# Trainium2, a transformer layer on 8 cores: evenly spaced first scores, and five copies out of PSUM moved from ScalarE to VectorE

## The chip, the cores and the metric

The kernel runs on 8 cores of one Trainium2 chip, two batch elements of 16 on each, with no traffic between cores. The metric is the device time of the slowest core in microseconds (us). Engines: PE is TensorE, PEld its weight load, DVE VectorE, ACT ScalarE, POOL GpSimd, SP SyncE.

## The reference

```python
# per batch element: T=512, E=128, H=16 heads of D=8
q, k, v = split(x @ Wqkv + bqkv);  q, k = rope(q), rope(k)
w = softmax(causal(q @ k.T * D**-0.5));  x1 = layernorm(x + (w @ v) @ Wproj + bproj)
# x1 goes to 16 experts of width 64 (top 4 out of the best 2 of 4 groups) and a shared one
c = gate weights (zero for experts not taken)
y = sum_e c_e * ((silu(x1 @ w1_e) * (x1 @ w3_e)) @ w2_e) + shared(x1);  out = layernorm(x1 + y)
```

## The kernel before

Each core holds two batch elements (b = 0, 1) of four groups of four heads: eight groups j = 0 to 7. For each group there are two passes over the scores. The **first pass** (`score_first` on PE, `reduce_first` on DVE) has ten units for each group: PE writes a unit into one of two PSUM banks `psA`, DVE takes the row maximum into `mx`. Units 0 to 3 have 512 columns, 4 to 7 have 384 and 128, 8 and 9 have 256 twice. POOL splits the maxima in three bf16 parts (`split_max`), PE turns them (item `m`), ACT copies them, and two DMAs put them into rows of `qs`, so that the **second pass** (`score_second` on PE, five units for each group) gives scores less their maximum. ACT takes the exponential, POOL applies the causal mask, and PE multiplies with the values (`weigh`, four parts, into the one bank `psO`). The weighted values are copied to `ot` in SBUF, PE turns them (item `ta`), and DVE divides by the row sum (`divide`) into `o`.

The order is written out by hand. A slot (j, u) is one second-pass unit u = 0 to 4 of group j. In a slot PE issues the second unit, one first unit, `weigh(j - 1, u)`, the rest of the slot's first units, and then the slot's item. `FIRST_ENDS` gives how many first units (of 80) are issued by the end of each slot, from slot (-2, 0) on. `ITEM_AT_SLOT` places PE work that goes through the bank `psM`: `m`, `ta`, `tb` (turns o), `tc` (projection; then DVE's `residual` writes r), `td` (turns x1), `te` (router logits), `ct` (turns the gate weights). Each item waits until the one before it has been read from `psM`, so PE, which runs its instructions in order, stops at an item whose input is late. `SIDE_AT_SLOT` places DVE's layer norm (`norm1`, 15 steps from the statistics to x1) and router (`start`, `groups`, `experts`, ending in c at L1347) of b = 0. Behind the slots come chunks n = 0 to 18 of the expert product. In chunk 0 PE issues, in this order, item `ta` of group 6, item `ct`, and the four parts of `weigh` of group 7; chunk 1 begins with `ta` of group 7. `copy_ot(j)` (L795) stands on ACT in slot (j + 1, 3), for group 7 in chunk 0. `copy_x1t(0)` (L803, L804) makes two copies of the turned x1 on ACT in slot (6, 4); `te` and the first expert product need them. The next group's `weigh` overwrites `psO` and so waits for `copy_ot` too.

Of the kernel before, what the change touches and what calls it, by code (L numbers as in the profile page):

```python
# [38 lines left out]
NG = B * G  # L39
# [22 lines left out]

A_UNITS = 10
UNITS = 5
FIRST_ENDS = [
    2, 4, 5, 5, 8,
    10, 12, 15, 16, 18,
    20, 23, 25, 26, 29,
    32, 34, 35, 36, 38,
    40, 42, 45, 47, 50,  # L70
    53, 54, 55, 57, 60,
    63, 64, 65, 67, 69,
    72, 75, 78, 80, 80,
    80, 80, 80, 80, 80,
    80, 80, 80, 80, 80,
]
MAX_AHEAD = 2


# [33 lines left out]
class Chain:  # L113
# [17 lines left out]
    (-1, 2): ("m", 0),  # L131
    (0, 1): ("m", 1),
    (1, 1): ("m", 2),
    (2, 1): ("ta", 0),
    (2, 2): ("m", 3),
    (3, 0): ("ta", 1),
    (3, 2): ("m", 4),
    (4, 0): ("ta", 2),
    (4, 1): ("m", 5),
    (5, 0): ("ta", 3),  # L140
    (5, 1): ("tb", 0),
    (5, 2): ("m", 6),
    (5, 3): ("tc", 0),
    (6, 0): ("ta", 4),
    (6, 1): ("m", 7),
# [17 lines left out]


FIRST_HIDDEN_AT = (7, 4)


def item_no(name, n):
# [39 lines left out]
def hidden_user(n):  # L208
# [14 lines left out]


SIDE_AT_SLOT = {
    (5, 3): [("norm1", 0, 0, 4)],
    (5, 4): [("norm1", 0, 4, 5)],
    (6, 0): [("norm1", 0, 5, 6)],
    (6, 2): [("norm1", 0, 6, 11)],
    (6, 3): [("norm1", 0, 11, 15)],  # L230
    (7, 0): [("start", 0, 0, 1)],
    (7, 2): [("start", 0, 1, 4), ("groups", 0, 0, 5), ("experts", 0, 0, 4)],
# [46 lines left out]
def layer_kernel(nc, x, xt_in, wqk_in, wv_in, bqkv, wproj, bproj, gwt_in, w1_in, w3_in, w2_in, consts, out):  # L279
    with ExitStack() as ctx:  # L280
# [47 lines left out]
        ot = sb("ot", [P, T])  # L328
# [107 lines left out]
        causal_done = sem("causal_done")  # L436
        pv_done = sem("pv_done")
        ot_copied = sem("ot_copied")
        item_full = sem("item_full")
        item_free = sem("item_free")  # L440
        gpsimd_own = sem("gpsimd_own")
# [52 lines left out]
        def rope_cosines(b, side):  # L494

            return OPENING_BANK[0]["k"] if (b, side) == (0, 1) else rope_cos[:, side, :]

        def split_add(engine, ops, b, side):
            engine.wait_ge(rope_ready[side], 2 * (b + 1))
# [258 lines left out]
        def _(act):  # L758
# [75 lines left out]
            def take_item(name, n):  # L834
                if name == "m":
                    copy_mrows(n)
                elif name == "tb":
                    copy_ot2(n)
                elif name == "td":
                    copy_x1t(n)  # L840
                elif name == "te":
                    exp_logits(n)
                elif name == "ct":
                    copy_ct(n)
# [6 lines left out]
            for j in range(NG):  # L851
                for u in range(UNITS):
                    act.wait_ge(b_scored, UNITS * j + u + 1)
                    if j >= 2:
                        act.wait_ge(pv_done, j - 1)
                    nc.scalar.activation(probs[:, j % 2, u, :], psB[(UNITS * j + u) % 2][:, :], ACT.Exp,  # L856
                                         scale=SCALE).then_inc(exp_done, 1)
                    if (j, u) in HIGH_WEIGHTS_AT:
                        n = HIGH_WEIGHTS_AT[j, u]
                        act.wait_ge(raw_loaded, 16 * 2)  # L860
                        nc.scalar.copy(high[n][:, :], raw[n]).then_inc(weights_high, 1)
                    if u == 3 and j:
                        copy_ot(j - 1)
                    take_item(*ITEM_AT_SLOT.get((j, u), ("", 0)))

# [7 lines left out]
            for n in range(LAST_STEP + 1):  # L873
                for one in ITEM_AT_CHUNK.get(n, ()):
                    take_item(*one)
                if n == 0:

                    act.wait_ge(weights_low, 2)
                if n < NCHUNKS:
                    silu(n)  # L880
                if n == 0:
                    copy_ot(NG - 1)
            normalise(0)
            normalise(1)

# [1 line left out]
        def _(pe):  # L887
# [24 lines left out]
            def item(name, n):  # L912

                no = item_no(name, n)
                if no > 1:
                    pe.wait_ge(item_free, no - 1)
                else:
                    pe.wait_ge(v_ready, 1)
                if name == "m":
                    if n == 0:  # L920
                        pe.wait_ge(identb_ready, 1)
                    pe.wait_ge(mparts_ready, n + 1)
                    last = nc.tensor.transpose(psM[:, :].bitcast(BF16)[0:SPLIT * HG * TT, 0:P],  # L923
                                               mparts[:, :, :, :, :].rearrange("p i s a t -> p (i s a t)"), identb[:, :])
                elif name == "ta":
                    pe.wait_ge(ot_copied, n + 1)
                    last = transposes([ot[:, P * t:P * t + P] for t in range(TT)])
                elif name == "tb":
                    last = transposes([o[:, t, :] for t in range(TT)])
                elif name == "tc":  # L930
                    pe.wait_ge(weights_loaded, 16 * WEIGHT_LOADS)
                    last = tiles_product(psM, ot2, wp[:, :], P)
                elif name == "td":
                    pe.wait_ge(x1_ready, n + 1)
                    last = transposes([x1[:, t, :] for t in range(TT)])
                elif name == "te":
                    last = tiles_product(psM, x1t[n], gwt[:, :], NEXP)
                elif name == "ct":
                    pe.wait_ge(c_ready, n + 1)
                    for t in range(TT):  # L940
                        if n == 0:
                            last = nc.tensor.transpose(psM[0:NEXP, P * t:P * t + P], c[:, t, :], identf[:, :])
                        else:
                            both = c_parts[:, t, :, :].rearrange("p s e -> p (s e)").bitcast(F32)
                            last = nc.tensor.transpose(psM[0:PICK_ROWS, P * t:P * t + P], both, identf[:, :])
                elif name == "ty":
                    pe.wait_ge(yt_ready, 1)
                    last = transposes([yt[:, P * t:P * t + P] for t in range(TT)])
                last.then_inc(item_full, 1)
# [73 lines left out]
            def weigh(j, part):  # L1023

                kt = (0, 1, 3, 2)[part]
                if part == 0:
                    pe.wait_ge(v_ready, j // G + 1)
                    if j:
                        pe.wait_ge(ot_copied, j)
                for h in range(HG):  # L1030
                    if part < 2 and h % 2 == 0:
                        pe.wait_ge(causal_done, UNITS * j + h + part + 1)
                    if part == 3 and h == 0:
                        pe.wait_ge(causal_done, UNITS * (j + 1))
                    unit, at = ((h // 2 * 2 + (kt > 0), T * (h % 2) + (0, 0, 0, 384)[kt]) if kt != 2 else (HG, T * (h % 2) + 256 * (h // 2)))
                    last = nc.tensor.matmul(psO[32 * h:32 * h + VCOLS, P * kt:T], v[j // G][:, kt, HG * (j % G) + h, :],  # L1036
                                            probs[:, j % 2, unit, at:at + T - P * kt], start=(part == 0), stop=(part == 3))
                if part == 3:
                    last.then_inc(pv_done, 1)
# [41 lines left out]
            def down(m):  # L1081
                b, at = m // NC1, columns(m)
                first, last = m % NC1 == 0, m % NC1 == NC1 - 1
                if is_shared(m):
                    pe.wait_ge(sh_ready, m + 1)
                else:
                    pe.wait_ge(a_ready[m in WEIGHT_ON_VECTOR], weighted_before(m) + 1)
                if first and b == 0:
                    pe.wait_ge(ot_copied, NG)
                elif first:  # L1090
                    pe.wait_ge(yt_ready, b)
                nc.tensor.matmul(psO[:, :], w2s[:, at], hidden_values(m), start=first, stop=last).then_inc(y_added, 1)  # L1092
# [34 lines left out]
        def _(dve):  # L1127
# [88 lines left out]
            def residual(b):  # L1216
                dve.wait_ge(item_full, item_no("tc", b))
                dve.wait_ge(xb_ready, b + 1)
                nc.vector.tensor_tensor(r[:, :, :], pmt(psM[:, :]), xb[b][:, :, :], ALU.add).then_inc(item_free, 1)

            def less_max(b):
                dve.wait_ge(item_full, item_no("te", b))
# [156 lines left out]
            for j in range(-MAX_AHEAD, NG):  # L1379
                for u in range(UNITS):  # L1380
                    for n in first_units(j, u):
                        reduce_first(*divmod(n, A_UNITS))
                    name, n = ITEM_AT_SLOT.get((j, u), (None, None))
                    if name == "ta":
                        divide(n)
                    elif name == "tc":
                        residual(n)
                    elif name == "te":
                        less_max(n)
# [9 lines left out]
            for n in range(LAST_STEP + 1):  # L1399
                for work in SIDE_AT_CHUNK.get((n, 0), ()):  # L1400
                    side_work(*work)
                if n < NCHUNKS:
                    gated(n)
                for m in WEIGHT_AT.get(n, ()):
# [59 lines left out]
```

## Time and profile before

| what | us |
|---|---|
| median of the 3 runs (lowest, highest) | 173.89 (173.51, 174.08) |
| profiled execution, its own time | 170.21 |
| its slowest core (5), first to last instruction | 168.3 |
| spans of cores 0 to 7 | 164.9, 165.5, 163.2, 166.8, 166.2, 168.3, 167.8, 165.0 |
| mean granted clock of cores 0 to 7 | 0.945, 0.924, 0.955, 0.934, 0.934, 0.923, 0.922, 0.956 |

The profiled execution is 3.7 us shorter than the median of the timed runs. It shows where the time lies and its differences carry over; its level does not. A granted clock of 1.00 is 2.4 GHz, 0.50 is 1.2 GHz. Unless another core is named, everything below is core 5. Group j's slots are found in the trace by their five exponentials: (3, 0) to (3, 4) at 61.2 to 69.9 us, group 4 at 69.9 to 79.2, group 5 at 79.2 to 90.4, group 6 at 90.4 to 97.7, group 7 at 97.7 to 104.4.

### The profile page before, as it was taken

Reading aid. Unit: us, or ns where it says so; the run is one execution under the profiler, and the core shown is the slowest. Engines: PE = TensorE matmul, PEld = TensorE weight load, DVE = VectorE, ACT = ScalarE, POOL = GpSimd, SP = SyncE. Lnnn points to the kernel's source line nnn. Section 1 sums busy time; section 2 is a strip of 40 time slices with the busy share of each in tenths; the row PEclk is TensorE's granted clock in tenths of the full one; section 3 lists DMA queues with packets and bytes.
Section 4 is the critical chain, followed back from the end, with each engine's and each line's share of the span. In section 5 each row is a group of like instructions: output and inputs, shape, how many; then the busy total and the mean of one; then the engine's idle time right before and its main releaser. Section 6 shows DMA issues by size and latency. Waiting matters only on the chain.

```text
span 168.3 us, 2677 instructions; the slowest of 8 cores (163.2 to 168.3 us)
## 1 busy us (share of the span) xinstructions
PE 142.2 (84%) x840; PEld 66.3 (39%) x840; DVE 124.8 (74%) x466; ACT 76.9 (46%) x108; POOL 69.2 (41%) x134
## 2 busy tenths in 40 slices
PE   7678595999999979798999698699977999999910
PEld 2456121123132323133333244287645666555200
DVE  4489699987698999959999728239947966555482
ACT  2324200446278876639376977642247232122301
POOL 8633613653324497828735555005329300004200
PEclk9999999555599999879999999999999999999985
DMA  5937740243501541000000000049800000000012
GB/s 142 227 76 219 224 121 0 61 133 94 189 3 15 152 129 47 7 0 3 0 5 4 3 4 0 8 104 240 161 0 0 0 2 0 0 0 4 6 56 62
DMA packets 9686, 10.52 MB, mean 62 GB/s; under 512 B 1548, under 2 KB 7564, under 8 KB 9660
## 3 DMA queue, kind: packets, MB, share of 16 engines
q1 hardware_dynamic: 8520, 9.49, 21.7%
q10 hardware_dynamic: 1152, 0.85, 2.1%
q8 instruction: 7, 0.11, 0.3%
q14 instruction: 7, 0.06, 0.2%
HBM read 6.54 MB, written 0.56 MB: 42 GB/s over the span
## 4 chain that ended last, share of the span: by engine, by line
PE 50%; DVE 36%; issue 5%; ACT 3%; ACTq 2%; DMA 1%; POOL 1%; SPq 0%; DVEq 0%; POOLq 0%
DVE psA L1199 12%; PE psO L1092 8%; PE psA L993 7%; PE psO L1036 7%; PE psB L1018 4%; PE psM L896 3%; PE psB L890 3%; PE psB L892 3%; PE psB L891 2%; PE psM L901 2%; DVE psB L1199 2%; PE psA L890 2%; DVE mx L1199 2%; PE psB L1105 2%; PE psA L892 2%
## 5 line engine op out<-in xcount | busy, mean ns | idle before, releaser
L1199 DVE CUSTOM_DVE_ANT_0 psA<-psA,mask 128x384 f32<-128x384 f32 (+2 forms) x112 | 51.9, 520 | 8.2 <-PE psA L993 8.1
L856 ACT ACTIVATE probs<-psB 128x1024 f32<-128x1024 f32 x40 | 40.5, 1028 | 17.7 <-PE psB L1018 17.3
L682 POOL TENSOR_SCALAR_AFFINE_SELECT probs<-probs 128x256 f32<-128x256 f32 (+1 forms) x56 | 23.6, 439 | 24.8 <-ACT probs L856 24.8
L993 PE MATMUL psA<-kz,qs 64*128 64x384 bf16 (+2 forms) x112 | 28.4, 341 | 6.0 <-DVE mx L1199 3.9
L1036 PE MATMUL psO<-probs,v 128*9 128x512 f32 (+3 forms) x256 | 24.2, 459 | 0.0
L1018 PE MATMUL psB<-qs,kz 64*128 64x128 bf16 (+3 forms) x128 | 19.7, 333 | 0.4 <-DMA qs<-mrows 0.3
L993 PEld LDWEIGHTS psA<-kz,qs 64*128 64x128 bf16 x112 | 8.1, 98 | 29.1 <-DVE mx L1199 23.6
L1092 PE MATMUL psO<-scratch,w2s 128*128 128x512 f32 x34 | 17.4, 607 | 1.0 <-DVE scratch L596 1.0
L1199 DVE DVE_READ_ACCUMULATOR2_ANT mx<- 128x1 f32 x128 | 17.8, 139 | 0.0
L871 ACT ACTIVATE scratch<-psB 128x512 f32<-128x512 f32 x11 | 6.6, 600 | 14.9 <-PE psB L892 14.8
L557 POOL TENSOR_TENSOR small<-small 128x4 f32<-128x4 f32 x3 | 0.6, 199 | 20.4 <-DVE small L547 20.3
L1018 PEld LDWEIGHTS psB<-qs,kz 64*128 64x128 bf16 x128 | 5.9, 98 | 7.6 <-issue 4.2
L871 ACT ACTIVATE scratch<-psA 128x512 f32<-128x512 f32 x7 | 4.2, 598 | 9.9 <-PE psA L892 9.7
L954 PE MATMUL psO<-noughts 128*128 128x512 bf16 x20 | 8.5, 474 | 0.0
L1092 PEld LDWEIGHTS psO<-scratch,w2s 128*128 128x128 f32 x34 | 5.9, 188 | 5.3 <-DVE scratch L596 2.5
L832 ACT COPY mrows<-psM 48x128 bf16<-48x128 bf16 x8 | 2.1, 258 | 12.3 <-PE psM L923 12.2
L1199 DVE CUSTOM_DVE_ANT_0 psB<-psB,mask 128x512 f32<-128x512 f32 (+3 forms) x16 | 7.4, 528 | 0.0
L1036 PEld LDWEIGHTS psO<-probs,v 128*9 128x9 f32 x256 | 4.1, 89 | 7.9 <-issue 7.4
L890 PE MATMUL psB<-xh,w1h 128*128 128x512 f32 x11 | 6.8, 615 | 0.0
L694 POOL CAST mparts<-mx 128x16 bf16<-128x16 f32 x8 | 1.6, 195 | 11.7 <-DVE mx L1199 11.7
L896 PE MATMUL psM<-identf,ot 128*128 128x128 f32 x32 | 5.6, 302 | 0.9 <-ACT ot L795 0.9
L1397 DVE TENSOR_TENSOR qs<-scratch,psB 128x512 f32<-128x512 f32 x5 | 3.3, 686 | 3.2 <-PE psB L892 3.2
(175 smaller groups left out, 259.4 us busy)
## 6 DMA issues: line engine op xcount, KB each, us to landing
qs<-parts SPq DMA_DIRECT2D x12, 128.0 KB
probs<-bounce_c SPq DMA_DIRECT2D x2, 640.0 KB, 9.9
kz<-parts SPq DMA_DIRECT2D x9, 128.0 KB
scratch<-in_w SPq DMA_DIRECT2D x2, 576.0 KB, 5.8
w2s<-in_w SPq DMA_DIRECT2D x1, 576.0 KB, 4.5
xt<-in_xt SPq DMA_DIRECT2D x2, 256.0 KB, 5.3
xb<-in_x SPq DMA_DIRECT2D x2, 256.0 KB, 6.3
probs<-bounce_c SPq DMA_DIRECT2D x2, 256.0 KB, 5.6
```

The lines of the kernel that those rows point to most:

```text
L682: return nc.gpsimd.affine_select(out=ap, in_=ap, compare_op=ALU.is_ge, fill=0.0, base=0, pattern=[[0, heads], [1, P]], channel_multiplier=-1)
L856: nc.scalar.activation(probs[:, j % 2, u, :], psB[(UNITS * j + u) % 2][:, :], ACT.Exp, scale=SCALE).then_inc(exp_done, 1)
L871: nc.scalar.activation(s[n % S_BUFS], hidden_bank(n, 0), ACT.Silu).then_inc(silu_ready, 1)
L890: nc.tensor.matmul(dst, weights_h, right_h, start=start, stop=False)
L892: return nc.tensor.matmul(dst, weights_l, right_h, start=False, stop=stop)
L896: last = nc.tensor.transpose(bank[:, P * t:P * t + P], source[t], identf[:, :])
L954: nc.tensor.matmul(bank, noughts[:, 0:P], noughts[:, :], start=True, stop=True)
L993: last = nc.tensor.matmul(first_bank(n)[:, col:col + width], qs[b][half(h), g, h // 2, P * qt:P * qt + P], kz[b][half(h), g, h // 2, 0:width],
L1018: last = nc.tensor.matmul(psB[n % 2][:, col:col + T - P * kt], kz[b][half(h), g, h // 2, P * kt:P * kt + P], qs[b][half(h), g, h // 2, P * ...
L1036: last = nc.tensor.matmul(psO[32 * h:32 * h + VCOLS, P * kt:T], v[j // G][:, kt, HG * (j % G) + h, :], probs[:, j % 2, unit, at:at + T - P ...
L1092: nc.tensor.matmul(psO[:, :], w2s[:, at], hidden_values(m), start=first, stop=last).then_inc(y_added, 1)
L1199: last = nc.vector.tensor_tensor_reduce(out=scores_at, in0=scores_at, in1=mask[:, T - width:T], scale=1.0, scalar=MASKED, op0=ALU.add, op1 ...
```

## The change

`FIRST_ENDS` becomes a formula from slot (0, 0) on: two first units in every slot. The number of first units issued by the end of the five slots of each group:

| group | before | after |
|---|---|---|
| 0 | 20 23 25 26 29 | 20 22 24 26 28 |
| 1 | 32 34 35 36 38 | 30 32 34 36 38 |
| 2 | 40 42 45 47 50 | 40 42 44 46 48 |
| 3 | 53 54 55 57 60 | 50 52 54 56 58 |
| 4 | 63 64 65 67 69 | 60 62 64 66 68 |
| 5 | 72 75 78 80 80 | 70 72 74 76 78 |
| 6 | 80 80 80 80 80 | 80 80 80 80 80 |

Items and side work that go with it move by a slot. Three of the eight copies to `ot` (groups 5, 6, 7) and the two copies of the turned x1 of b = 0 go from ACT to DVE, at the same slots; a second semaphore `ot_moved` counts the moved ones.

```diff
-FIRST_ENDS = [ 2, 4, 5, 5, 8, 10, 12, 15, 16, 18, 20, 23, ... ]
+FIRST_ENDS = [2, 4, 5, 5, 8, 10, 12, 15, 16, 18] + [min(A_UNITS * (j + 2) + 2 * u, A_UNITS * 8) for j in range(8) for u in range(UNITS)]
 MAX_AHEAD = 2
...
-    (2, 1): ("ta", 0),
-    (2, 2): ("m", 3),
+    (2, 0): ("ta", 0),
+    (2, 1): ("m", 3),
     (3, 0): ("ta", 1),
-    (3, 2): ("m", 4),
+    (3, 1): ("m", 4),
...
-    (5, 1): ("tb", 0),
-    (5, 2): ("m", 6),
+    (5, 1): ("m", 6),
+    (5, 2): ("tb", 0),
     (5, 3): ("tc", 0),
...
+MOVED_FROM = 5
...
-    (5, 3): [("norm1", 0, 0, 4)],
-    (5, 4): [("norm1", 0, 4, 5)],
-    (6, 0): [("norm1", 0, 5, 6)],
-    (6, 2): [("norm1", 0, 6, 11)],
+    (6, 0): [("norm1", 0, 0, 5)],
+    (6, 1): [("norm1", 0, 5, 8)],
+    (6, 2): [("norm1", 0, 8, 11)],
     (6, 3): [("norm1", 0, 11, 15)],
...
+        def wait_ot(engine, n):
+            if n > MOVED_FROM:
+                engine.wait_ge(ot_moved, n - MOVED_FROM)
+            else:
+                engine.wait_ge(ot_copied, n)
...
-                elif name == "td":
+                elif name == "td" and n == 1:
                     copy_x1t(n)
...
-                    if u == 3 and j:
+                    if u == 3 and 0 <= j - 1 < MOVED_FROM:
                         copy_ot(j - 1)
...
-                if n == 0:
-                    copy_ot(NG - 1)
...
+            def move_ot(j):
+                dve.wait_ge(pv_done, j + 1)
+                dve.wait_ge(item_full, item_no("ta", j - 1))
+                nc.vector.tensor_copy(ot[:, :], psO[:, :]).then_inc(ot_moved, 1)
+
+            def move_x1t(b):
+                dve.wait_ge(item_full, item_no("td", b))
+                nc.vector.tensor_copy(xh[b][:, :], psM[:, :])
+                nc.vector.tensor_copy(x1t[b][:, :], psM[:, :]).then_inc(item_free, 1)
...
+                    if u == 3 and j - 1 >= MOVED_FROM:
+                        move_ot(j - 1)
                     name, n = ITEM_AT_SLOT.get((j, u), (None, None))
                     if name == "ta":
                         divide(n)
+                    elif name == "td":
+                        move_x1t(n)
...
             for n in range(LAST_STEP + 1):
                 for work in SIDE_AT_CHUNK.get((n, 0), ()):
                     side_work(*work)
+                if n == 0:
+                    move_ot(NG - 1)
                 if n < NCHUNKS:
                     gated(n)
```

## Rows read from the trace of the kernel before

**Rows 1.** The page: granted clock in 40 slices of the span, in tenths.
```profile
...
PEclk9999999555599999879999999999999999999985
...
```

**Rows 2.** Windows on core 5, one group of heads each; columns named first.
```profile
core 5: us, PE busy (x) PEld busy (x) DVE busy (x) ACT busy (x) POOL busy (x), PEclk, DMA share, GB/s
...
61.20:69.90 8.70, 7.62 (x69) 2.65 (x69) 8.09 (x37) 5.59 (x9) 7.49 (x14) 1.00 0.23 73
...
90.40:97.70 7.30, 5.79 (x65) 1.94 (x57) 5.06 (x26) 6.54 (x10) 4.37 (x12) 1.00 0.01 2
...
```

**Rows 3.** PE timeline, core 5, slot (3,0): start us, us, instruction.
```profile
...
61.67 1.05 PE L1036 MATMUL psO<-probs,v 128*9 128x512 f32 x8
...
```

**Rows 4.** DVE timeline, core 5, the same columns.
```profile
...
75.84 0.57 DVE L1199 CUSTOM_DVE_ANT_0 psA<-psA,mask 128x384 f32<-128x384 f32 x1 [0.71 <-PE psA L993]
...
83.44 0.70 DVE L1199 CUSTOM_DVE_ANT_0 psA<-psA,mask 128x512 f32<-128x512 f32 x1
...
89.19 0.69 DVE L1219 TENSOR_TENSOR r<-psM,xb 128x512 f32<-128x512 f32 x1 [0.15 <-PE psM L901]
...
104.95 0.23 DVE L1347 SCALAR_TENSOR_TENSOR c<-marked,scores 128x64 f32<-128x64 f32 x1
105.10 0.24 DVE L1209 RECIPROCAL rden<-psM 128x16 f32<-128x16 f32 x1
105.38 0.29 DVE L1211 TENSOR_TENSOR o<-psM,rden 128x128 f32<-128x128 f32 x1
...
```

**Rows 5.** Waits from 54 to 90 us, core 5, then core 4: us, times, longest.
```profile
...
DVE psA L1199 <- PE psA L993: 2.9, 6, 1.2
...
DVE psA L1199 <- PE psA L993: 1.5, 6, 0.4
...
```

**Rows 6.** Chain that ended last, core 5: start us, us, what.
```profile
...
94.64 1.32 DVE x L1259 x4
...
98.02 1.00 PE psM L901 x8
...
160.10 0.45 PE psA L1123 x2
...
```

**Rows 7.** ACT timeline, core 5.
```profile
...
97.24 0.59 ACT L804 COPY x1t<-psM 128x512 f32<-128x512 f32 x1
...
108.75 0.58 ACT L795 COPY ot<-psO 128x512 f32<-128x512 f32 x1
...
```

**Rows 8.** PE timeline, core 5, at the wait for x1 and behind the second pass.
```profile
...
96.09 0.63 PE L896 MATMUL psM<-identf,x 128*128 128x128 f32 x4 [1.50 <-DVE x L1259]
...
103.98 0.60 PE L896 MATMUL psM<-identf,ot 128*128 128x128 f32 x4
105.72 0.60 PE L942 MATMUL psM<-identf,c 128*16 128x128 f32 x4 [1.15 <-DVE o L1211]
106.26 2.34 PE L1036 MATMUL psO<-probs,v 128*9 128x512 f32 x32
109.47 0.63 PE L896 MATMUL psM<-identf,ot 128*128 128x128 f32 x4 [0.87 <-ACT ot L795]
...
```

**Rows 9.** Windows of PE alone, core 5; the column behind busy is the granted clock.
```profile
28.00:29.00 1.00, 0.00 (x0) 1.00 0.00 0
...
30.00:31.00 1.00, 1.00 (x5) 0.50 0.00 0
...
162.00:163.00 1.00, 0.00 (x0) 0.86 0.00 0
```

**Rows 10.** Line L1259 (x1) on core 4, then on core 6: first and last start.
```profile
...
L1259 DVE TENSOR_SCALAR x<-r,mv,small x8: 339/343/437, 92.6 to 121.0; 128x128 f32<-128x128 f32 x8
...
L1259 DVE TENSOR_SCALAR x<-r,mv,small x8: 340/343/437, 94.0 to 122.6; 128x128 f32<-128x128 f32 x8
...
```

**Rows 11.** Line L1347 (the router's last step) on core 2, then on core 5.
```profile
...
L1347 DVE SCALAR_TENSOR_TENSOR c<-marked,scores x2: 225/228/230, 100.8 to 130.7; 128x64 f32<-128x64 f32 x2
...
L1347 DVE SCALAR_TENSOR_TENSOR c<-marked,scores x2: 224/228/231, 104.9 to 135.8; 128x64 f32<-128x64 f32 x2
...
```

More of the change, by code:

```diff
@@ L64 @@
 UNITS = 5
[L65 to L76, printed above, removed]
+FIRST_ENDS = [2, 4, 5, 5, 8, 10, 12, 15, 16, 18] + [min(A_UNITS * (j + 2) + 2 * u, A_UNITS * 8) for j in range(8) for u in range(UNITS)]
 MAX_AHEAD = 2
@@ L438, in layer_kernel @@
         ot_copied = sem("ot_copied")
+        ot_moved = sem("ot_moved")
         item_full = sem("item_full")
@@ L925, in item @@
                 elif name == "ta":
-                    pe.wait_ge(ot_copied, n + 1)
+                    wait_ot(pe, n + 1)
                     last = transposes([ot[:, P * t:P * t + P] for t in range(TT)])
@@ L1028, in weigh @@
                     if j:
-                        pe.wait_ge(ot_copied, j)
+                        wait_ot(pe, j)
                 for h in range(HG):
@@ L1088, in down @@
                 if first and b == 0:
-                    pe.wait_ge(ot_copied, NG)
+                    wait_ot(pe, NG)
                 elif first:
```

## The prediction, on record before the changed kernel ran

> **What bounds the kernel now.** I read the page's strip of the granted clock first, then the windows by group, the waits, the chain that ended last, and last the timelines of the engines around the moved instructions. The strip shows where PE runs at 1.2 GHz: from about 30 to 46 us on this core, and again around 70 us [rows 1]. In the windows by group the reader is to see that the middle groups belong to DVE: group 3 takes 8.7 us, with DVE busy for 8.1 and PE, overlaps included, for 7.6 [rows 2]. The waits say how much DVE could still gain there: from 54 to 90 us it waited for a first unit for 1.5 us in all on core 4, and for 2.9 on core 5, where the second fall of the clock makes one wait of 1.2 [rows 5]. So the first pass runs at DVE's pace, nearly without holes.
>
> From 89 us on there are no first units left, and still DVE sets the end. The chain goes through the residual, the layer norm and x1 (the last step begins at 94.64 and ends at 95.96), the router logits on PE at 98.02, and the router to c at 104.95 [rows 4, 6]. PE waits 1.50 us for x1, and 1.15 us for the divide that ends at 105.67, before it can turn the gate weights at 105.72 [rows 4, 8]. Whatever is put on DVE between 89 and 105.7 us, ahead of x1 or of that divide, is put on the path. Behind c all follows at a fixed distance: on core 2, c starts at 100.8 in a span of 163.2, on core 5 at 104.9 in 168.3, that is 62.4 and 63.4 us to the end [rows 11]. Two cores 4.1 us apart at c are 5.1 apart at the end; nothing takes a delay back.
>
> **The pacing.** The change calls it a lead of one group instead of two. The table of ends says otherwise: `MAX_AHEAD` stays 2, in slot (j, 1) the first units of group j + 2 still begin, and the lead shrinks by 0 to 4 units of 80, most at slots (5, 2) and (5, 3). What changes is the spacing, 2 in each slot for 3, 1, 1, 2, 3, and the last first unit comes in slot (6, 0) instead of (5, 3). DVE's work stays the same to the unit. It can gain only its waits, at most 1.5 us and 2.9 where the clock falls [rows 5]. Walking one group, with 0.65 us for a 512-column unit and 0.88 for one of 384 and 128 (the rows' 0.70, and 0.57 with a shorter one behind it, overlap by some 0.05) [rows 4], DVE now misses about 0.3 us in a group, at the unit behind part 1 of `weigh`, where PE needs some 0.8 us (three quarters of part 0's 1.05, as it has three quarters of its columns) and 0.3 for the unit itself, and DVE only 0.65; before it was the unit behind part 0 [rows 3]. But in group 5 items `tb` and `tc` now stand between first units, and the same walk gives 0.5 us more of waits there, as `residual` is late for the units behind it. I take 0, with the bounds -1.5 and +0.7. The maxima's split on POOL moves a slot earlier and has its ten units complete one slot before PE asks for them; cover gone, it costs PE some 0.4 us at group 7's item `m`, in time that PE has (below). The earlier `ta` of group 0 waits for nothing new.
>
> **Copy of group 5 in slot (6, 3).** No row shows a DVE copy out of PSUM. Bounds: 0.57 (384 columns, bank in and out) and 0.69 (512 columns, PSUM plus SBUF, `residual`) [rows 4]; I take 0.65, near the second, as it has the same source and width. It stands ahead of norm1's steps 11 to 14, so x1 is late by it, and all of DVE's queue behind. `weigh` of group 5 is done in PE time before that, so no wait is added. +0.65 (0.57 to 0.69). The residual itself goes ahead of four first units; its 0.69 is only moved.
> The Trainium skill (VectorE: DVE Perf Modes, "The TRN2 errata") puts a PSUM to SBUF copy on VectorE at 120 cycles plus one per element at 0.96 GHz, by estimate 0.66 us at 512. By that the copies together would cost 0.03 us more than I take; no row shows it.
>
> **The two copies of x1 turned.** On ACT they start at 96.76 and the second ends at 97.83; PE is through with `weigh` of slot (7, 0) at 98.01 and starts the logits at 98.02 [rows 6, 7]. Two DVE copies end at about 96.76 + 1.30 = 98.06, so PE starts some 0.15 late. +0.15 (0 to 0.25). DVE has nothing else then. That ACT has 1.1 us less to do is worth nothing, as no chain here goes through its exponentials.
>
> **Copy of group 6 in slot (7, 3), the large term.** Before, ACT made it in time for PE to turn it at 103.98, while DVE was in the router, and DVE divided right behind c, 105.10 to 105.67 [rows 4, 8]. Now DVE's in-order queue has all of the router, slot (7, 2), ahead of the copy. PE stands at item `ta` of group 6, first in chunk 0, and behind it in PE's queue are `ct`, the four parts of the last `weigh`, `ta` of group 7 and all of the expert product. Counted from c's end at 105.18: copy 0.65, 105.83; hand-over 0.13 (as from ACT's copy, end 109.33, to PE at 109.47 [rows 7, 8]), 105.96; transposes 0.63, 106.59; hand-over and divide 0.62, 107.21; `ct` at 107.25 instead of 105.72. +1.5 (1.3 to 1.6). ScalarE's copy of c, the table load and silu(0) are late by the same.
>
> **Copy of group 7 in chunk 0.** From the end of `weigh` (106.26 + 2.34 = 108.60) PE waited 0.87 us for ACT's copy, which stood behind silu [rows 7, 8]. On DVE it is 0.07 + 0.65 + 0.13 = 0.85. Nothing; gated(0) stands behind it for 0.5 us, and PE asks for that only with hidden product 3.
>
> Serial sum: 0 + 0.65 + 0.15 + 1.5 + 0 = +2.3 us.
>
> **The clock.** PE now waits longer for x1. Before, it had 94.59 - 89.19 = 5.4 us of work between the projection and its stop at x1's item [rows 4, 8]. Of this some 2.2 (`weigh` part 0 with 1.05, an item `ta` with 0.60, two second units at some 0.3) [rows 3, 8] now come before or right at the last first unit; from that unit's start to the stop PE has 0.3 + 0.6 + 3.2 = 4.1. DVE needs about 1.1 from there to finish that unit, then 95.96 - 89.88 = 6.1 as before from the residual's end to x1's, and the copy's 0.65 [rows 4, 6]. So PE idles about 3.7 us where it idled 1.50 [rows 8]. What idle time did to the clock: after a gap with no matmul from 28 to 29 us the granted clock was at 0.50 by 30 [rows 9], and at the end, with the last matmul over at 160.55, it was falling before 163 [rows 6, 9]. The gap of 1.50 us at 94.6 left it at 1.00. 3.7 us is beyond all of these, so I expect a fall near x1's item. Its price: cores 4 and 6 differ in x1's first start by 94.0 - 92.6 = 1.4 us [rows 10], and core 6 is, with core 5, one of the two whose clock fell at 70 us. +1.4 (0.8 to 2.0).
> The Trainium skill (TensorE: Matmul & The Clock Gate, "HAM oscillation — how this bites in real kernels") says that waits between bursts of matmuls put the array back to half clock, so that each burst begins slow; it speaks against this change, and rows 9 agree. By it the sum is 3.7, without it 2.3.
>
> **The time.** 170.21 + 2.3 + 1.4 = 173.9 for an execution like the profiled one. That one is 3.7 us under the median of the runs, so the difference is put on the median: 173.89 + 3.7 = 177.6, about +2%.
>
> **The rivals.**
> Serial only: the clock holds, or the fall near x1 comes but the one at 70 us goes, since PE's work in the groups is spread more evenly. Then 173.89 + 2.3 = 176.2. For it: six cores of eight have no fall at 70, so for them there is nothing to win; against: 3.7 us idle.
> Two falls: around `ta` of group 6 PE idles 2.0 us and again 0.6 for the divide, before 1.15 in all [rows 8]. A second fall stretches the last `weigh` and what follows by 1.4: 173.89 + 5.1 = 179.0.
> Faster, the other side: even spacing frees DVE of all its waits, -1.5, and takes away the fall at 70 on the slowest core, -1.4, and PE's clock holds at x1: 2.3 - 2.9 = -0.6, 173.3. It decides only if the pacing brings more than 2.3. For it speaks that the slowest cores are those with that fall; against, that it needs all of DVE's waits, and my walk leaves 0.3 a group.
> No difference: the late `ta` of group 6 is made good behind c, for instance where `weigh` waits for bounced gate weights anyway. 173.9. Against it: the fixed 62.4 to 63.4 us from c to the end [rows 11].
>
> **Chances.** Forecast 0.42 (own range 176.8 to 178.4), serial only 0.30, two falls 0.12, no difference 0.07, faster 0.09. The range 175.0 to 179.4 reaches over the serial sum less half a us of each bound and over the second fall; it leaves out the last two and the tails. A measurement of this kernel tells about 0.3% (0.5 us) from no change. Faster by more than that 0.09, within it 0.08, slower 0.83.
>
> **What would show it.** In the changed profile: DVE's waits for first units between 54 and 90 us near 1.5; a DVE copy line of 0.65 us, five times; PE's item before x1 idle for 3 us or more, with windows at 0.50 behind it; `ta` of group 6 on PE after c instead of before, and `ct` 2.1 us from c's end instead of 0.5. It would be wrong if first units leave DVE gaps of more than 2 us (then slower still), if c comes more than 1.5 us earlier than before on cores with an unchanged opening, or if the distance from `ct` to the end shrinks.

## The result, and the profile after

The median of ten runs goes from 173.79 to 175.5 us. The ratio of the kernels is 1.0303, with a 95% interval of 1.0267 to 1.0338: slower. It is larger than that of the medians because it leaves out the runs over 1.5% above their kernel's fastest, among them before's many runs in which one to four single cores end at 171 to 173 us with a mean clock of 0.88 to 0.90; below, "undisturbed" runs are those with no core under a mean clock of 0.85, so single late cores stay in. The profiled executions are 170.21 us before and 174.84 after, +4.63; their slowest cores 168.3 and 173.1, +4.8.

The page of the changed kernel, core 7, its slowest: span, busy time, granted clock in 40 slices.

```profile
span 173.1 us, 2677 instructions; the slowest of 8 cores (170.5 to 173.1 us)
...
PE 143.6 (83%) x840; PEld 66.4 (38%) x840; DVE 126.8 (73%) x471; ACT 74.9 (43%) x103; POOL 69.5 (40%) x134
...
PEclk9999998556999999999998559789999999999995
...
```

Against [rows 1] the half-speed stretch at 70 us is gone and two new ones stand behind the middle, at about 95 to 104 us and between 108 and 117. The waits of 54 to 90 us (us, times, longest), alike on all eight cores:

```profile
...
DVE psA L1194 <- PE psA L988: 2.3, 9, 0.4
...
```

That is 2.3 us where the cores of before without a fall had 1.5 [rows 5]. The PE timeline of the stretch (start us, us, instruction, idle time before it):

```profile
...
89.71 0.22 PE L918 MATMUL psM<-identb,mparts 128*48 128x128 bf16 x1 [0.50 <-POOL mparts L697]
...
95.15 1.09 PE L891 MATMUL psM<-identf,x 128*128 128x128 f32 x4 [3.38 <-DVE x L1264]
...
96.71 1.90 PE L1031 MATMUL psO<-probs,v 128*9 128x512 f32 x8
98.54 1.89 PE L896 MATMUL psM<-gwt,x1t 128*128 128x16 f32 x8
...
108.44 0.63 PE L891 MATMUL psM<-identf,ot 128*128 128x128 f32 x4 [1.38 <-DVE ot L1219]
109.75 0.60 PE L937 MATMUL psM<-identf,c 128*16 128x128 f32 x4 [0.68 <-DVE o L1206]
110.28 4.03 PE L1031 MATMUL psO<-probs,v 128*9 128x512 f32 x32
115.22 0.63 PE L891 MATMUL psM<-identf,ot 128*128 128x128 f32 x4 [0.91 <-DVE ot L1219]
...
```

PE waits 0.50 us for the split maxima of group 7 and 3.38 for x1, against 1.50 [rows 8]. The transposes that follow take 1.09 us where they took 0.63, `weigh` part 0 takes 1.90 and the logits 1.89. Then `ta` of group 6 comes at 108.44 after an idle 1.38, `ct` at 109.75 after another 0.68, and the last `weigh` takes 4.03 us, where it took 2.34 [rows 8]. The DVE timeline of the same core:

```profile
...
92.12 0.69 DVE L1219 COPY ot<-psO 128x512 f32<-128x512 f32 x1
...
96.28 0.69 DVE L1223 CAST xh<-psM 128x512 fp32r<-128x512 f32 x1 [1.27 <-PE psM L891]
96.89 0.68 DVE L1224 COPY x1t<-psM 128x512 f32<-128x512 f32 x1
...
107.47 0.23 DVE L1352 SCALAR_TENSOR_TENSOR c<-marked,scores 128x64 f32<-128x64 f32 x1
107.61 0.69 DVE L1219 COPY ot<-psO 128x512 f32<-128x512 f32 x1
109.11 0.26 DVE L1204 RECIPROCAL rden<-psM 128x16 f32<-128x16 f32 x1 [0.81 <-PE psM L891]
...
114.38 0.69 DVE L1219 COPY ot<-psO 128x512 f32<-128x512 f32 x1 [4.69 <-PE psO L1031]
...
```

Three copies of `ot` and the two of x1 are here, 0.69 us each and 0.61 from one start to the next. c starts at 107.47 and is done at 107.70; the copy of group 6 stands right behind it. Windows of PE alone, in which the second number is the busy time and the one behind the count the granted clock:

```profile
...
90.00:92.00 2.00, 1.78 (x26) 1.00 0.01 3
92.00:94.00 2.00, 0.00 (x0) 0.88 0.01 3
94.00:96.00 2.00, 0.85 (x4) 0.50 0.00 0
...
102.00:104.00 2.00, 2.00 (x18) 0.56 0.00 0
...
108.00:110.00 2.00, 0.88 (x7) 1.00 0.00 0
110.00:112.00 2.00, 2.00 (x16) 0.65 0.05 11
112.00:114.00 2.00, 2.00 (x24) 0.50 0.02 5
114.00:116.00 2.00, 1.09 (x14) 1.00 0.57 150
...
```

On core 7 the clock fell while PE stood idle (its last matmul before had started at 91.39) and stayed at 1.2 GHz, with PE busy from 95.15 on, to about 103.8. It fell again at 110.6, behind the two short waits, and was back by 114. On cores 3, 4 and 6 the first fall came only after the wait: x1's transposes still took 0.63 us there, and the clock was at 0.50 from about 96 us on. So PE can be at work again when the clock falls.

Where the 4.8 us come from, slowest core against slowest core (5 before, 7 after), read from starts and ends in the timelines:

| stretch | before | after | difference |
|---|---|---|---|
| start to x1's end | 95.94 | 95.01 | -0.93 |
| x1's end to c's end | 9.24 | 12.69 | +3.45 |
| c's end to `ct` | 0.54 | 2.05 | +1.51 |
| `ct` to `ta` of group 7 | 3.75 | 5.47 | +1.72 |
| `ta` of group 7 to the last matmul | 51.40 | 50.45 | -0.95 |

The first row is negative as core 5 of before had the fall at 70 us. The last row is no effect that this study explains: both kernels have cores with 50.5 us there and others with up to 51.5. Median core against median core x1 ends 1.14 us later (93.91, 95.05), and the last matmul 6.25 us later (158.41, 164.66).

### The profile page after: what moved, and what is told of

The parts are those of the page before. It is cut to its first block, busy times and chain, and to the rows that moved or that the text cites. A ratio compares the mean times of both kernels' runs of the same rounds, so it can differ in the third digit from the quotient of the medians.

```text
span 173.1 us, 2677 instructions; the slowest of 8 cores (170.5 to 173.1 us)
## 1 busy us (share of the span) xinstructions
PE 143.6 (83%) x840; PEld 66.4 (38%) x840; DVE 126.8 (73%) x471; ACT 74.9 (43%) x103; POOL 69.5 (40%) x134
## 4 chain that ended last, share of the span: by engine, by line
PE 52%; DVE 35%; issue 5%; DMA 4%; POOL 1%; ACT 1%; ACTq 0%; DVEq 0%; POOLq 0%
DVE psA L1194 12%; PE psO L1031 10%; PE psO L1087 8%; PE psA L988 7%; PE psM L891 5%; DMA wqk<-in_wqk 4%; PE psB L1013 4%; PE psM L896 3%; DVE psB L1194 2%; PE psB L887 2%; PE psB L885 2%; PE psB L886 2%; PE psO L949 2%; DVE mx L1194 2%; PE psB L1100 2%
## 5 line engine op out<-in xcount | busy, mean ns | idle before, releaser
L988 PE MATMUL psA<-kz,qs 64*128 64x384 bf16 (+3 forms) x112 | 28.7, 330 | 5.2 <-DVE mx L1194 3.4
L1031 PE MATMUL psO<-probs,v 128*9 128x512 f32 (+3 forms) x256 | 25.8, 490 | 0.0
L1013 PE MATMUL psB<-qs,kz 64*128 64x128 bf16 (+3 forms) x128 | 21.6, 334 | 0.0
L988 PEld LDWEIGHTS psA<-kz,qs 64*128 64x128 bf16 x112 | 7.5, 97 | 27.9 <-DVE mx L1194 21.1
L1013 PEld LDWEIGHTS psB<-qs,kz 64*128 64x128 bf16 x128 | 6.7, 98 | 5.4 <-issue 2.4
L684 POOL TENSOR_TENSOR xl<-x1t,xh 128x512 fp32r<-128x512 f32 x2 | 2.5, 1266 | 9.2 <-ACT x1t L801 5.4
```

The lines of the kernel that those rows point to most:

```text
L988: last = nc.tensor.matmul(first_bank(n)[:, col:col + width], qs[b][half(h), g, h // 2, P * qt:P * qt + P], kz[b][half(h), g, h // 2, 0:width],
L1013: last = nc.tensor.matmul(psB[n % 2][:, col:col + T - P * kt], kz[b][half(h), g, h // 2, P * kt:P * kt + P], qs[b][half(h), g, h // 2, P * ...
```

## The experiments

What stood open: which of the two halves of the change, spacing or copies, lets PE's clock fall at x1; whether PE's own idle time is the cause; and why the kernel before has late single cores. The table gives for every run its profile's eight cores: PE's idle time before x1's item, the length of the stretches named above, the median end of the last matmul, and the undisturbed timed runs. Cores with a fall in the first pass are counted over 54 to 88 us.

| kernel | idle before x1's item | x1 to c (cores over 9.4) | c to `ct` | `ct` to `ta` 7 | last matmul | falls in first pass | timed |
|---|---|---|---|---|---|---|---|
| before | 1.50 | 9.24 (0 of 8) | 0.54 | 3.75 | 158.4 | 2 of 8 | 169.0 to 170.5 in 6, 172.8 to 175.0 in 19 |
| changed | 3.38 | 10.6 to 12.7 (8) | 2.05 | 5.47 on 5 cores | 164.7 | 0 | 174.4 to 176.0 in 7, 177.2, 177.4 |
| spacing only | 2.90 | 10.8 to 13.1 (6) | 0.55 | 3.75 | 162.7 | 0 | 172.8 to 173.4 |
| copies only | 2.90, 3.06 | 10.7 to 12.3 (8) | 2.05 | 5.42 to 5.47 on 6 | 164.9 | 3 | 175.5 to 176.3 in 3, 179.1 |
| group 5's copy only | 2.90 to 3.06 | 10.8 to 12.3 (8) | 0.55 | 3.75 | 162.7 | 1 | 173.2, 178.0 |
| changed, group 6's copy on ScalarE | 3.38 | 10.8 to 13.1 (8) | 0.55 | 3.78 | 163.1 | 0 | 173.8 to 175.9 |
| changed, wait for x1 filled | 0.25 | 9.38 (0) | 2.05 | 5.06 to 5.48 on 5 | 162.0 | 1 | 172.1, 174.0 |
| changed, all waits filled | 0.25 | 9.38 (0) | 2.05 | 3.78 | 161.0 | 0 | 170.6, 171.9 |
| spacing only, a third filled | 1.94 | 9.2 to 12.4 (5) | 0.55 | 3.75 | 160.8 | 0 | 172.2 to 173.0 |
| spacing only, filled | 0.21 | 9.23 (0) | 0.54 | 3.75 | 159.3 | 0 | 169.1 to 170.1 |
| same, opening filled too | 0.21 | 9.23 (0) | 0.55 | 3.75 | 159.2 | 0 | 170.0, 170.3 |
| before, wait for x1 filled | 0.00 | 9.23 (0) | 0.55 | 3.75 | 159.3 | 3 | 169.6, 173.8, 174.1 |

(On one to three cores each of four runs, c to `ct` was 1.4 to 1.5 us instead of 0.55, with PE still at 1.2 GHz there.)

**Spacing alone.** All copies stay on ScalarE.

```diff
 # the changed kernel, with
...
+MOVED = ()            # no copy of ot on VectorE
...
-                elif name == "td" and n == 1:
+                elif name == "td":
                     copy_x1t(n)
```

> The kernel before with the new spacing of first units, its items and its norm1 steps; all eight copies to ot and both copies of the turned x1 stay on ScalarE. Theory (the spacing lets PE run ahead, so it idles at x1's item and its clock falls; the copies are a separate cost): PE idles about 2.8 us before x1's item on every core, the clock falls there, and from x1's end to c's end it takes 10.5 to 12.5 us instead of 9.24; c to the gate weights' transposes stays 0.54 us, no second fall. Time 1.5 to 3.5 us over the kernel before's undisturbed runs. Rival (the clock falls only because copies on VectorE make x1 later): x1 to c stays at 9.2 to 9.5 us and the time is within 0.8 us of before.

PE idles 2.90 us on every core, and six of eight fall, where the theory had all eight. PE timelines of two cores of the one execution, first core 4, then core 5; the same wait, and only on core 4 half the clock:

```profile
...
95.14 1.08 PE L892 MATMUL psM<-identf,x 128*128 128x128 f32 x4 [2.90 <-DVE x L1265]
...
98.52 1.89 PE L897 MATMUL psM<-gwt,x1t 128*128 128x16 f32 x8
...
```

```profile
...
94.90 0.63 PE L892 MATMUL psM<-identf,x 128*128 128x128 f32 x4 [2.90 <-DVE x L1265]
...
96.76 1.07 PE L897 MATMUL psM<-gwt,x1t 128*128 128x16 f32 x8
...
104.53 0.60 PE L938 MATMUL psM<-identf,c 128*16 128x128 f32 x4 [1.15 <-DVE o L1207]
...
```

Spacing alone makes PE run ahead and costs 1.5 to 3.9 us on the cores that fall. The rival is out. The timed runs, 172.8 to 173.4, lie about 3 us over before's best and at or under most of before's, which points at something that the spacing takes away (below).

**Copies alone,** with the old spacing.

```diff
 # the kernel before's FIRST_ENDS, items and norm1 steps, and
+MOVED = (5, 6, 7)     # copies of ot on VectorE, and move_x1t
```

> The kernel before with the five copies on VectorE and the old spacing. Theory: x1 is 0.6 us late, PE idles some 2.1 us before its item, which is near the border, so the clock falls there on some cores or none; c to the gate weights' transposes takes 2.05 us instead of 0.54; a fall of the clock behind it on about half the cores (weigh of group 7 up to 1.7 us longer). Time 2.3 to 4 us over before. Rival (copies cause all of it): the x1 to c stretch is 10.5 to 12.5 us on all cores as in the changed kernel, and the time is the changed kernel's, 4.6 us over.

The theory missed here, and the rival's numbers came: not 2.1 but 2.90 to 3.06 us of idle time, falls on all eight cores, and the changed kernel's time. But spacing alone has its falls too, so either half of the change is enough. The copy costs more than itself in the old order.

**Group 5's copy alone,** to see why.

```diff
+MOVED = (5,)          # old spacing, x1's copies on ScalarE
```

> The kernel before with one copy moved to VectorE, that of group 5. It splits the copies' part of x1's delay. Theory: x1's end is 8.4 us behind the last reduced unit instead of 6.95 (the copy 0.61, the rest VectorE's wait for weigh of group 5, which the old spacing has PE reach no sooner), PE idles 2.9 us for x1, and the clock falls there on most cores, x1 to c 10.7 to 13.1 us. c to the gate weights' transposes 0.55, no second fall. Rival (the copies of the turned x1 and of group 6 are needed for the fall at x1): 9.24 us on 6 or more cores.

The same 2.90 to 3.06 us and falls on all eight cores; c to `ct` is as before on five of them. One line of the DVE timeline, core 4, tells the rest:

```profile
...
89.52 0.69 DVE L1232 COPY ot<-psO 128x512 f32<-128x512 f32 x1 [0.42 <-PE psO L1044]
...
```

VectorE waits 0.42 us for `weigh` of group 5, then copies 0.61. x1's end is 8.3 to 8.5 us behind the last reduced unit where it was 6.9 to 7.0. The rest, 0.4 to 0.5, stands behind the copy: there three small steps and x1's four take 2.56 us on this core, and 2.00 on core 4 of before. Why they are longer isn't shown.

**Group 6's copy back on ScalarE,** the rest as changed.

```diff
-MOVED_FROM = 5
+MOVED = (5, 7)        # 6 is copied by ScalarE in slot (7, 3), as before
```

> The changed kernel with one copy, that of group 6, back on ScalarE. Theory: ta of group 6 goes back ahead of c, c to the gate weights' transposes is 0.54 us again, and with PE's idle time there short the second fall goes too, so weigh of group 7 is 2.3 us on all cores. Time 1.5 to 3.2 us below the changed kernel. x1 to c is as in the changed kernel, 10.6 to 12.7 us. Rival (the copy is hidden and only the clock costs): within 0.5 us of the changed kernel.

PE timeline of core 2:

```profile
...
107.34 0.60 PE L890 MATMUL psM<-identf,ot 128*128 128x128 f32 x4
109.01 0.60 PE L936 MATMUL psM<-identf,c 128*16 128x128 f32 x4 [1.07 <-DVE o L1205]
109.54 2.34 PE L1030 MATMUL psO<-probs,v 128*9 128x512 f32 x32
112.79 0.63 PE L890 MATMUL psM<-identf,ot 128*128 128x128 f32 x4 [0.90 <-DVE ot L1218]
...
```

`ta` of group 6 is ahead of c again and the last `weigh` takes 2.34 us on all cores. The large serial term, 1.5 us, and the second fall, 1.7, are this one copy's. The last matmul is 1.6 us earlier on the median core, though five of its eight cores, at 13.0 to 13.1 us from x1 to c, stayed at half clock for longer than any did in the changed kernel's profile. The timed runs, 173.8, 174.1 and 175.9 us, are less than the expected 1.5 us below the changed kernel's (174.97, the median of its seven from 174.4 to 176.0): the time's forecast missed, the stretches' came.

**The wait for x1 filled,** nothing else changed.

```diff
+                    if (j, u) == (6, 4):
+                        keep_warm(psA[0][:, :], 14)      # 14 matmuls of zeros
                     if u == UNITS - 1 and (j, u) in ITEM_AT_SLOT:
```

> The changed kernel with 14 matmuls of zeros (about 3 us) on PE in slot (6, 4), into a PSUM bank that nothing uses then, in the time that it waits for x1. Nothing else is taken out or moved. Theory (the longer stretch from x1 to c is the clock's): granted clock 1.00 on all cores from x1's item on, x1's end to c's end back to 9.3 to 9.5 us from 10.6 to 12.7, time 1.5 to 3 us below the changed kernel. Rival (it is not PE's own idle time that lowers the clock, or zeros do not count): no change, or slower by what the filling delays x1's item.

PE timeline of core 2 (one record of the 14 is missing):

```profile
...
91.82 2.97 PE L949 MATMUL psA<-noughts 128*128 128x512 bf16 x13 [0.16 <-issue]
95.04 0.63 PE L891 MATMUL psM<-identf,x 128*128 128x128 f32 x4 [0.25 <-DVE x L1266]
...
97.05 1.06 PE L896 MATMUL psM<-gwt,x1t 128*128 128x16 f32 x8
...
105.02 0.63 PE L891 MATMUL psM<-identf,ot 128*128 128x128 f32 x4 [1.77 <-DVE ot L1221]
...
106.86 4.03 PE L1031 MATMUL psO<-probs,v 128*9 128x512 f32 x32
...
```

x1's transposes take 0.63 us again, the logits 1.06, and x1 to c is 9.38 us on all eight cores. It is PE's idle time that the fall at x1 hangs on. The 9.38 instead of 9.24 is the price of the two x1 copies on VectorE, 0.14. Behind c nothing is filled, and the last `weigh` still takes 4.03.

**All waits filled.**

```diff
+                if n == 0:
+                    pe.wait_ge(exp_done, UNITS * NG - 1)    # the zeros go into a bank of psB
                 for one in ITEM_AT_CHUNK.get(n, ()):
+                    if n < 2:
+                        keep_warm(psB[0][:, 0:T], {("ta", 6): 5, ("ct", 0): 2, ("ta", 7): 3}[one])
                     item(*one)
```

> The changed kernel with its wait for x1 filled by 14 matmuls of zeros on PE, and besides with 5, 2 and 3 of them ahead of the transposes of group 6, of the gate weights, and of group 7 in chunks 0 and 1. Theory (the fall behind c comes from PE's idle time around the moved copy of group 6): granted clock 1.00 on all cores from x1 to the end of the last weigh, so gate weights' transposes to those of group 7 take 3.75 to 3.85 us on all cores, where only the first wait filled gave 5.1 to 5.5 on five of eight; c to the gate weights' transposes stays 2.05, as the fills only take idle time. Time 1 to 1.7 us below the kernel with one wait filled. Rival (the second fall follows from the load of the weigh itself or from the die): still 5.1 to 5.5 us on about half the cores.

```profile
...
105.62 0.63 PE L891 MATMUL psM<-identf,ot 128*128 128x128 f32 x4 [0.68 <-DVE ot L1225]
...
106.92 0.60 PE L937 MATMUL psM<-identf,c 128*16 128x128 f32 x4 [0.24 <-DVE o L1212]
107.46 2.34 PE L1031 MATMUL psO<-probs,v 128*9 128x512 f32 x32
...
```

The PE timeline of core 2: the last `weigh` is back to 2.34 us, on all eight cores. c to `ct` stays 2.05. The run fills all three waits behind c at once, so it doesn't tell which of them the second fall needs. With no fall left the changed kernel's last matmul on the median core is 2.6 us behind before's: 1.5 for group 6's copy, 1.1 at x1's end, 0.14 for x1's copies (medians, so they don't add up to the tenth). That is the serial part of the change, measured; 2.3 was forecast.

**Spacing alone, with the wait filled, whole and by a third.** The spacing-only kernel with `keep_warm` of 12 and of 4 in slot (6, 4).

> The new spacing with all copies on ScalarE, and 12 matmuls of zeros in PE's wait for x1. Theory: no fall of the clock at x1 and none at 70 us, x1 to c 9.24 us, c to the gate weights' transposes 0.55, to group 7's 3.75. Last matmul on the median core at 158.8 to 159.4 us, 0.4 to 1 us behind the kernel before's undisturbed 158.4, because x1 is late by the 0.8 us that the spacing alone showed; on the slowest core not behind it, as the fall at 70 us is gone. Timed 170 to 172 us, below both kernels' medians. Rival (the spacing costs more than the clock's falls): no better than 173 us.

> The new spacing alone, all copies on ScalarE, with only 4 matmuls of zeros in the wait for x1, so that 2.0 us of PE's 2.9 stay idle. With 1.5 us idle no core of the kernel before fell, with 2.9 six of eight did. Theory (the idle time decides by its length): falls on 0 to 4 of 8 cores, x1 to c 9.24 us on the others. Rival (any wait longer than before's is enough): 6 to 8 cores with 10.7 to 13.1 us.

With the whole wait filled no core falls between 50 us and the end; granted clock of core 3, its slowest:

```profile
...
PEclk9999999555799999999999999999999999999995
...
```

Timed 169.1 to 170.1 us in four runs, where before's runs beside it gave 170.3, 174.0, 174.2 and 174.7. So it is some 5 us under the changed kernel. Against the kernel before it gains nothing where before is at its best (169.0 to 170.5 in 6 of 25 runs; on the median core the last matmul is even 0.9 us later); it gains only against before's runs with late single cores.

With a third filled, 1.94 us of idle time is left and five cores of eight fall, one more than the theory allowed and one fewer than the rival. PE timelines of core 5, then of core 4; on core 5 the clock falls only during `weigh`, at about 96.3 us:

```profile
...
94.88 0.63 PE L892 MATMUL psM<-identf,x 128*128 128x128 f32 x4 [1.94 <-DVE x L1267]
...
95.76 1.42 PE L1032 MATMUL psO<-probs,v 128*9 128x512 f32 x8
97.11 1.89 PE L897 MATMUL psM<-gwt,x1t 128*128 128x16 f32 x8
...
```

```profile
...
94.49 0.63 PE L892 MATMUL psM<-identf,x 128*128 128x128 f32 x4 [1.94 <-DVE x L1267]
...
96.35 1.07 PE L897 MATMUL psM<-gwt,x1t 128*128 128x16 f32 x8
...
```

In the profiles 1.50 us before x1 gave a fall on none of eight cores, 1.94 on five, 2.90 on six of eight with the new spacing, 2.90 to 3.06 on all sixteen with the old, 3.38 on all sixteen. The length counts, but not alone: with the same 2.90 us the clock held on two cores.

**The opening filled too.** Seven matmuls of zeros ahead of the first turned maxima.

> As the one before, and 7 matmuls of zeros (1.5 us) ahead of the first turned maxima, where PE idles 1.6 us at 27.5 us and its clock then falls for 6 to 16 us in every run so far. Theory (it is that gap that lowers the clock): the fall moves back or goes, the last first unit is reduced 0.5 to 3 us earlier. Rival (the stretch is too thin in work for the array as a whole, the gap alone does not decide): the fall stays, its length differs from core to core as before, no gain.

Inconclusive for the time: the fall starts at 32 to 35 us instead of 29 to 31 on the eight cores and ends at 41 to 45 where it ended at 41 to 44; four cores have one more at 20 to 29 us, where two had it. x1's end on the median core is 0.3 us earlier, and the timed runs are 170.0 and 170.3. The fall moves and doesn't go, which is nearer to the rival.

**The kernel before with its wait filled.**

> The kernel before as it is (old spacing, all copies on ScalarE), with 6 matmuls of zeros (1.3 us) in its 1.5 us wait for x1. The open question: in most runs of the kernel before the slowest core needs about 172 us where the median core needs 166, which no run of the new spacing with its wait filled showed (slowest core 167 to 168). Theory A (the slowest core is one whose clock falls at x1, the 1.5 us wait being just long enough on one core in eight): the slowest core comes to 167 to 169 us, 169 to 170.5 us timed, as with the new spacing. Theory B (it is the old spacing's fall at 70 us, where three first units at the head of a slot leave PE in holes, and which may last longer than the 3.5 us in the one profile of it): unchanged, 173 to 175 us timed, slowest core near 172, and in the profile falls near 70 us on some cores.

Theory A does not hold: two of the three undisturbed timed runs have single cores at 171.6 to 172.1 us, though in the profile no idle time is left at x1. In the profile three cores fall in the middle of the first pass; windows of core 3:

```profile
...
54.00:88.00 34.00, 30.76 (x262) 0.95 0.12 34
70.00:72.00 2.00, 2.00 (x11) 0.63 0.00 0
72.00:74.00 2.00, 2.00 (x11) 0.52 0.00 0
...
```

Over all profiles 9 of 32 cores with the old spacing have a fall between 54 and 88 us. With the new spacing 1 of 64 has one, the end of a fall that began before 54. The new spacing, with the items that move with it, does take this fall away. Whether it is also the one behind the 172 us cores is open. None of the six undisturbed runs of the filled new spacing has such a core, but two of the changed kernel's nine have a single core at 175.4 and 175.5 us with a mean clock of 0.89, and no profile caught one of these cores.

## Why the prediction came out as it did

The time was inside the range and the side right, and the mechanism forecast was there. But 175.5 lies only 0.5 us above the range's lower end, outside the forecast's own 176.8 to 178.4, and nearer to the serial rival's 176.2 than to 177.6, though the clock did fall. That the number came out is in part luck: three sizes, the base and the weight of one rival were not as put.

- Copy of group 6: +1.5 forecast, 1.51 measured, and taken back whole by moving that one copy. Right in its parts: copy 0.61 of time for 0.65, PE idle again before `ct`.
- Copy of group 5: +0.65 forecast (0.57 to 0.69). With the new spacing it is 0.61 long and adds no wait, as forecast. But x1's end is only 0.48 us later behind the last reduced unit (6.63 us, with spacing alone 6.15), just under the lower bound, and PE's idle time grows by the same 0.48. The steps behind the copy do not keep their lengths: x1's four steps take 1.11 to 1.12 us on all eight cores, with spacing alone 1.43. So the assumption that missed is that all behind the copy is late by its whole length.
- Copies of x1: +0.15 forecast, 0.14 measured.
- Copy of group 7: 0 forecast. From the end of `weigh` to `ta` 0.91 us for 0.87. Right.
- The spacing: 0 forecast, bounds -1.5 and +0.7. VectorE's waits went from 1.5 to 2.3 us, +0.8, just beyond the upper bound, and x1 is 0.76 late on the median core with spacing alone. They are nine waits of at most 0.4 us; how many stand at the projection's items, the reason named for the upper bound, wasn't separated.
- PE's idle time at x1: 3.7 us forecast with the wait for the maxima in it; 3.38 + 0.50 measured.
- The clock: a fall near x1 was forecast, and it came on all eight cores. Its price was mis-sized: 1.4 us (0.8 to 2.0), taken from the fall at 70 us. Here x1 to c took 10.6 to 12.7 us against 9.38 with the wait filled, so the fall cost 1.2 to 3.3 us, 3.3 on the slowest core. The fall at 70 us lasted some 3.5 us, in a stretch where VectorE sets the pace. Here the chain runs through PE's transposes, `weigh`, logits and transposes again, and the fall lasted some 10 us on core 7.
- The second fall was a rival with 0.12. It came on five cores of eight, the slowest among them, for 1.7 us (1.4 forecast). The step that failed is the weight put on it. PE's waits there were 1.38 and 0.68 us on core 7, with 0.63 us of work between them, where the prediction had 2.0 and 0.6; on the five cores that fell the first was 1.38 to 1.78, on the three that held 0.32 to 1.34. With the wait for x1 filled, though, three cores held after 1.77 us, so its length alone doesn't decide. No run fills one wait alone, so it isn't shown that the two count together.
- The fall at 70 us stayed in the forecast's base and went only in two rivals. In the changed kernel's profile no core has it.
- The level, 177.6, was made by adding 3.7 to the median of 173.89. The sum was too small: 4.8 measured on the slowest core, about 5 by the ratio of 1.0303. And the base didn't fit it: eight of before's ten runs lie at 172.8 to 174.3, where its runs with late single cores lie, and the median rose by only 1.7. The two errors partly cancel, and 175.5 is nearer to the forecast than its steps were. Why late single cores add so much less to the changed kernel's median isn't shown.

The Trainium skill's rule (TensorE: Matmul & The Clock Gate, "HAM oscillation — how this bites in real kernels"), that waits between bursts make the next burst begin at half clock, agrees with the traces in part: filled waits, no fall, and 3.38 us of waiting gave one on every core; but after 2.90 us two cores of eight stayed at full clock, and after 1.50 us all did.

## What to carry to other kernels

An in-order engine that is idle on average is no free place for a copy: look what stands ahead of the copy in its queue at that moment, and who stops for it. When work is taken out of PE's way ahead of a wait, the wait grows, and PE may pay for it afterwards at half clock; count the idle time that a change adds, even where it is off the path. Matmuls of zeros in the wait for x1 left x1's end where it was (6.6 us behind the last reduced unit, with and without them) and gave back 2.7 us on the median core here.

## What the runs showed of the hardware

At 1.2 GHz PE was busy without a hole for over 8 us (95.15 to 103.8) before the clock came back, while the fall at 70 us ended after about 3.5. With the same 2.90 us of idle time, spacing alone gave 10.8 to 13.1 us from x1 to c on the cores that fell, so the idle time did not set how long a fall lasted.

A small VectorE instruction took seven times its usual time beside a POOL instruction on a 128x512 operand, once on each of the eight cores (L558: 1.14 to 1.16 us, median of its nine 0.16). DVE, then POOL timeline of the changed kernel, core 7:

```profile
...
123.21 0.16 DVE L554 TENSOR_TENSOR small<-small 128x4 f32<-128x4 f32 x1
123.40 0.16 DVE L556 TENSOR_TENSOR small<-small 128x4 f32<-128x4 f32 x1
123.59 1.15 DVE L558 SCALAR_TENSOR_TENSOR small<-small 128x4 f32<-128x4 f32 x1
...
```

```profile
...
123.43 1.30 POOL L593 TENSOR_TENSOR scratch<-qs,probs 128x512 f32<-128x512 f32 x1 [2.12 <-DVE qs L1406]
```

The same kind of step takes 0.16 us before and 1.15 here; it began 0.16 us after POOL's and ended with it, at 124.74 and 124.73. That POOL's instruction is what held it is a reading of the two times; no run separates them.
